# A two-layer gated block with mixtures of experts: the routers' loops without the 128-column product per tile

## The diff under test

In the loop over tiles of both routers, the product of 128 columns at the head of every pass but the first is left out: 17 in router 0 and 5 in router 1. The products ahead of the loops (`fills[0]`) and in the waits behind them (`fills[1]` to `fills[3]`, and those at the start of the experts) stay.

```diff
                     self.fill(pe, fills[0], BM)
                     for t in range(t0, T + 2):
                         n = t - t0
-                        if n:
-                            self.fill(pe, 1, BM, P)
                         if t < T:
                             pe.wait_ge(s_norm, n + 1)
                             if n >= 4:
```

## What the kernel has to compute

```python
x = x + tanh(g_xattn[0]) * retention(layernorm(x), ctx, ctx, Wq, Wk, Wv)
x = x + tanh(g_ffn[0])   * experts_top1(layernorm(x), router_w, router_b, w1, w2)
x = x + tanh(g_xattn[1]) * perceiver(ctx, layernorm(x), ln_w, ln_b, Wq, Wk, Wv, Wout)
x = x + tanh(g_ffn[1])   * experts_top2(layernorm(x), Wg, W1, W2, W3)

# the router in each experts part
logits = x @ router_w + router_b        # (2048 x 256) @ (256 x 8)
expert(s) = argmax or top_k(logits)     # gates by a softmax
```

## Baseline

| | us |
|---|---|
| time, median of 3 runs | 1302.09 (1300.36 to 1302.64) |
| the profiled execution's own time | 1295.03 |
| its span | 1293.3 |
| TensorE matmul busy (PE) | 1208.0 (93%) |
| of it `fill`, L169, x128 | 53.8 |
| of it the routers' transposes, L536, x40 | 7.6 |
| of it the routers' logits, L544, x64 and x16 | 8.2 and 2.0 |

### Profiler output for the unedited kernel

One profiled execution on the slowest core, in us unless ns is written; L12 is line 12 of the kernel. 1 busy time (PEld: TensorE's weight loads), 2 busy tenths in 40 slices (PEclk: granted clock), 3 DMA queues, 4 the chain that ended last, 5 costly groups with the idle time before them and its releaser, 6 DMA issues. The chain is left out here.

```text
span 1293.3 us, 22995 instructions
## 1 busy us (share of the span) xinstructions
PE 1208.0 (93%) x6903; PEld 1020.5 (79%) x6904; DVE 898.8 (69%) x1553; ACT 759.3 (59%) x1434; POOL 552.0 (43%) x513
## 2 busy tenths in 40 slices
PE   6998899999998899999999999999987899999995
PEld 4566588888876788778887888788855899999995
DVE  5675666666636888578867887688756576777763
ACT  3112566666636788468855886577713566666662
POOL 0000233333334667256734584395502455555552
PEclk9999999999999999999999999999999999999998
DMA  8602767666712224222422342144049522222221
GB/s 283 244 1 67 275 234 242 234 239 220 259 62 82 66 66 114 66 66 66 115 66 60 71 99 66 32 92 114 9 156 351 168 38 34 40 33 37 37 37 25
DMA packets 54175, 147.68 MB, mean 114 GB/s; under 512 B 10624, under 2 KB 30848, under 8 KB 45920
## 3 DMA queue, kind: packets, MB, share of 16 engines
q1 hardware_dynamic: 41296, 129.56, 32.5%
q0 software_dynamic: 9792, 16.71, 6.5%
q10 hardware_dynamic: 3024, 0.60, 0.2%
HBM read 97.61 MB, written 14.63 MB: 87 GB/s over the span
## 5 line engine op out<-in xcount | busy, mean ns | idle before, releaser
L1675 POOL TENSOR_TENSOR p_Pr<-p_Pr,p_den 128x1024 f32<-128x1024 f32 x128 | 242.6, 1896 | 229.0 <-DVE p_den L1552 228.9
L820 PE MATMUL ps<-e_Ws,e_xT 128*128 128x342 f32 (+1 forms) x1488 | 306.2, 354 | 2.8 <-DVE e_xT L963 2.8
L820 PEld LDWEIGHTS ps<-e_Ws,e_xT 128*128 128x128 f32 x1488 | 247.2, 190 | 23.5 <-issue 3.6
L1451 ACT CAST p_Ph<-ps 128x512 fp32r<-128x512 f32 x256 | 138.2, 591 | 76.7 <-PE ps L1299 76.1
L1560 DVE TENSOR_TENSOR p_Pl<-ps,p_Ph 128x512 fp32r<-128x512 f32 x256 | 164.0, 682 | 22.8 <-ACT p_Ph L1451 22.4
L1547 DVE TENSOR_REDUCE p_nmax<-ps 128x1 f32<-128x1024 f32 x128 | 154.7, 1208 | 12.7 <-PE ps L1290 12.7
L969 DVE TENSOR_TENSOR e_act<-e_act,ps 128x342 f32<-128x342 f32 (+1 forms) x124 | 71.5, 577 | 117.0 <-PE ps L820 110.6
L1441 ACT ACTIVATE p_Pr<-ps,p_nmax 128x1024 f32<-128x1024 f32 x128 | 144.3, 1127 | 13.9 <-DVE p_nmax L1547 13.5
L1290 PE MATMUL ps<-p_K,p_Q 128*128 128x512 f32 x512 | 144.9, 404 | 3.3 <-DMA p_Q<-p_qHL 3.2
L958 DVE TENSOR_TENSOR e_Ws<-W_all,e_Ws 128x684 fp32r<-128x684 f32 x156 | 132.2, 869 | 16.0 <-ACT e_Ws L892 15.9
L1299 PE MATMUL ps<-const,p_Pr 128*128 128x128 f32 x1024 | 135.6, 275 | 7.2 <-DVE p_Pl L1560 4.1
(11 more groups left out here) (218 smaller groups left out, 1998.6 us busy)
## 6 DMA issues: line engine op xcount, KB each, us to landing
Z<-in_We SPq DMA_DIRECT2D x24, 1024.0 KB, 5.3
e_W<-in_We SPq DMA_DIRECT2D x22, 1024.0 KB, 5.5
W_all<-in_We SPq DMA_DIRECT2D x8, 2136.0 KB, 14.0
p_K<-p_kHL SPq DMA_DIRECT2D x60, 256.0 KB, 4.4
p_Q<-p_qHL SPq DMA_DIRECT2D x60, 256.0 KB, 4.0
W_down<-in_We SPq DMA_DIRECT2D x1, 8192.0 KB, 24.1
p_kv<-p_hold SPq DMA_DIRECT2D x6, 512.0 KB, 5.6
X<-in_x SPq DMA_DIRECT2D x1, 2048.0 KB, 12.3
```

The costliest lines, as they stand in the source:

```text
L820: mm = pe.matmul(out, lhs(i, k), rhs(j, k), start=start and m == 0, stop=stop and m == len(parts) - 1)
L1451: act.copy(Ph[(t // 2) % 2][:, 4 * g:4 * g + 4, (t % 2) * P:(t % 2 + 1) * P], ps[:, BTA + g, :].rearrange("p (c q) -> p c q", q=P)).then_i ...
L1675: pool.tensor_tensor(Pr[t % 3][:], Pr[t % 3][:], den[:, t:t + 1].broadcast_to([P, KEYS]), ALU.mult).then_inc(s_norm, 1)
```

## Measured

About level: a run takes 0.39% less time than it did.

The changed kernel takes 1293.24 us (median of 20 runs, 1289.86 to 1298.44); the kernel before, run beside it 20 times, takes 1300.19 us (1292.51 to 1302.64). The ratio is 0.9961 (95% interval 0.9949 to 0.9974), which is 5.1 us of 1300 (3.4 to 6.6). The means, 1299.06 and 1293.92 us, differ by 5.1 us too; the two medians happen to lie further apart, 6.95 us.

A forecast was written before the change was run, and what follows sets the result against it. The prediction took TensorE to bound router 0's loop, with VectorE waiting for logits in both routers. Gains of 3.7 us in router 0 and 0.9 us in router 1 took 1302.1 to 1297.5 us, range 1295.3 to 1304.5 us.

The forecast's parts named there:

- That TensorE bounds the loop, not VectorE or ScalarE: Router 0's loop: it runs at TensorE's pitch, 0.89 us a tile, while ScalarE's copy takes 0.37 us and VectorE waits.
- 3.7 us in router 0: Router 0's loop: gain claimed from leaving out 17 products of 128 columns at 0.22 us each.
- a tile of 0.67 us: Router 0's loop: claimed time per tile without the product, still above the copy's 0.37 us and the normalising's 0.33 us.
- 0.9 us in router 1: Router 1's loop: gain claimed from leaving out five products, 1.1 us, taken as 0.9 us for the copies' latency.
- The copies' latency: Router 1's loop: claimed to become visible with only four tiles, so 0.9 us was taken instead of 1.1 us.
- That the rest moves forward as a whole: Behind the logits of both routers: VectorE's dependent row sets each block's end and moves forward whole; nothing is added.
- The rival, a granted clock that halves inside router 0's loop: Router 0's loop: remaining work too light, clock falls to 0.50, experts begin low; about 1306 us, chance of slower 0.22.
- The forecast's argument against it: Against the clock halving in router 0's loop: a stretch with TensorE busy only 2.05 of 4 us kept 1.00.
- The forecast's price for the whole rival: Router 0's loop: about ten tiles at 1.34 instead of 0.89 us, 4.5 us lost against some 1.3 us won.
- 1302.1 less 4.6 is 1297.5 us: Whole kernel: the starting time of 1302.1 us less both routers' gains of 4.6 us gives the forecast time.
- The range: Whole kernel: predicted time between 1295.3 and 1304.5 us around 1297.5 us.

## Review

### Why the prediction was right in its direction and wrong in its time

**What the main cause is.** TensorE bounds both routers' loops over tiles, and the product taken out of each pass was TensorE time on the path: with all of them out and the granted clock at 1.00, router 0's loop, from its first transposes to VectorE's reading of the logits, took 10.49 us instead of 14.61 us, and router 1, from the start of its normalising to that reading, 3.82 us instead of 4.70 us, 5.0 us less in all. With two products in each pass instead of one the loops grew by 3.80 and 1.11 us and the kernel by 5.6 us (3.1 to 8.0). Part of the gain is paid back, because in some executions the clock halves inside router 0's loop: in the first trace of the changed kernel that loop took 11.36 us. What was measured is 0.9961 of the time before (0.9949 to 0.9974), 5.1 us, and in a second comparison 0.9978 (0.9957 to 0.9999), 2.9 us.

**That TensorE bounds the loop, not VectorE or ScalarE: right.** VectorE still waited 4.63 us for the logits after the change, and ScalarE's copy of 0.37 us still waited 0.24 us in each tile.

**3.7 us in router 0: right in kind, mis-sized.** The forecast was a tile of 0.67 us, by taking 0.22 us for the product from 0.89 us. Measured were 0.62 us, as long as the clock was whole, and 4.12 us for the loop. The 0.22 us had been read where a product stands behind transposes. In a full pass it stands behind the logits, and from its start to the transposes behind it are 0.30 us (108.72 to 109.02 before); without it, the transposes then take 0.25 instead of 0.22 us until the logits start. That makes 0.27 us for each full pass. The first three products gave less, 0.46 us together: the fourth transposes started 1.77 us after the first before (106.36 to 108.13), and 1.31 us after (102.78 to 104.09). The twelve full passes then gave 3.25 us in the trace at the full clock and the last two 0.41 us.

**0.9 us in router 1: right.** It was 0.88 us, and the same when router 1 alone was changed. The copies' latency is in it as forecast: with two products out ahead of the first logits, these start 0.85 us after the first transposes (948.11 to 948.96) instead of 1.10 us (954.36 to 955.46), and the trace has their weight load released by ScalarE's copy.

**That the rest moves forward as a whole: right.** From the reading of the logits to the start of the experts it took 14.19 us before and after.

**The rival, a granted clock that halves inside router 0's loop: it was priced as one or the other, and it is both.** It came in the changed kernel's first trace after some 9 us of the loop, which left 3.25 us of the gain; in the kernel with router 0's products alone left out after some 6 us, which left 0.6 us; and not at all in the second trace of the changed kernel. That the wide products help to keep the clock is shown by making them 8 columns wide: in the one trace of that kernel the clock fell after some 5 us, the kernel took 8.7 us more than before (6.4 to 11.0), and the mean granted clock of all its nine runs was 0.975 to 0.979, against 0.980 to 0.993 in 30 runs of the kernel before. The forecast's argument against it, that a stretch with TensorE busy 2.05 of 4 us had kept 1.00, did not carry over: here the clock fell while the engine was busy 3.00 of 3.00 us. The forecast's price for the whole rival, 4.5 us lost against 1.3 us won, needs the fall some 4 us into the loop; none of the three traces without the products had it so early, and the earliest, after some 6 us, cost 3.5 us (a loop of 14.02 against 10.49 us).

**"1302.1 less 4.6 is 1297.5 us": this is the step that failed.** The start of the sum was too high: 1302.1 us was the median of three executions, and 20 of the same kernel have a median of 1300.19 us and a mean of 1299.06 us. The difference of 4.6 us was nearly right, since the runs side by side give 5.1 us (3.4 to 6.6). By the means, the changed kernel's 1293.92 us lies 3.6 us under the forecast, 3.0 us of it from the start and 0.5 us from the difference. The two medians happen to lie 6.95 us apart, so by medians the miss is 4.3 us, 1.9 us from the start and 2.4 us from the difference, and 1293.24 us falls below the range, which began at 1295.3 us. A fourth time of the kernel before was there to see: its profiled execution had taken 1295.03 us.

**The range began only 2.2 us under the forecast, while executions spread over eight to twelve.** Three runs of the kernel before lay within 2.3 us; 30 took 1292.1 to 1304.4 us, and the changed one 1289.9 to 1298.4 us in 20. The clock goes with it: over the 20 runs of the changed kernel the time and the mean granted clock correlate at -0.82, over the 30 of the kernel before at -0.86, with 0.8 and 1.0 us more for each 0.001 of clock less. The traces of the kernel before and of the changed kernel show where such differences come from: the eight products ahead of router 0's loop took 5.37 us in one and 3.67 us in the other, the first eighteen of layer 1's experts 3.07 and 5.47 us. The Trainium skill, page "TensorE: Matmul & The Clock Gate", Part 1, says that the clock's transition is not tied to the start of a kernel, so that the same kernel has different numbers of slow products from run to run. These traces agree.

**What stays open.** The changed kernel has two traces and every other kernel one, so how often the clock falls in the loop is not known. Nor is it known what decides it: in the trace without products whose loop kept the clock, the eight products just ahead of it had run mostly at the low clock (5.24 us); in the two whose clock fell they had run at the full clock (3.67 us). With 8-column products it fell although the clock had been low ahead of the loop (5.37 us), so this alone does not decide. The mean clock is lower without the products (0.984 over 20 runs and 0.983 over 12, against 0.986 over 30 and over 23). Worked out as span x 2 x (1 - clock), with each run's own span and clock, an estimate is about 42 us at the low clock in the 20 runs against 36 us in the 30, and 45 us in the 12 against 38 us in the 23 on the same chip. Where it lies the runs do not show: the second trace of the changed kernel has a mean of 0.984 with a loop at 1.00. Whether a few products kept in the late passes hold the clock was tried and not settled: that loop took 12.83 us at a clock of 1.00, but the kernel took 0.9990 of the time before (0.9972 to 1.0008), and the loop without any product kept the clock once too.

### What to carry to other kernels

A product that is there to keep TensorE's clock up is not free in a loop that TensorE itself bounds: each pass pays for it. (What such products cost or save in TensorE's waits no run here varied.) Whether it earns that back depends on how early the clock would fall without it: here 17 products cost 4.1 us and their absence cost 0 to 3.5 us in the three traces, so leaving them out won. Before forecasting an absolute time, look at how far a kernel's executions spread: three runs of the kernel before within 2.3 us hid a spread of twelve, and the difference of the stages, forecast from the trace at 4.6 us, came within half a microsecond of the 5.0 us at the full clock, where the total did not.

### What the runs showed of the hardware

- Inside router 0's loop the granted clock fell from 1.00 to 0.50 in stretches in which TensorE's matmul records, whose ends are modelled, leave no gap (3.00 of 3.00 us busy). What ran in the kernels without the products was two transposes of 128 columns and four matmul records of 8 columns for each tile. The Trainium skill, page "TensorE: Matmul & The Clock Gate", section "HAM oscillation — how this bites in real kernels", tells of falls in the gaps that waiting for a DMA leaves. The falls measured in this loop came without such a gap, at 3.00 of 3.00 us busy.
- A product of 8 columns in place of one of 128 took nearly as long at the full clock (a tile of 0.84 us against 0.89 us), and with it the kernel was 8.7 us slower (6.4 to 11.0), of which router 0's loop, most of it at the low clock, makes 6.8 us in its trace.
- At the low clock the pitch of a tile (the time from one tile's transposes to the next's) nearly doubled, from 0.62 to 1.17 us, and with the narrow product from 0.84 to 1.60 us: the loop stayed bound by TensorE at either level, and VectorE waited 7.31 and 12.82 us for the logits.
